# Weight sums, halves' sums and norms in other slots of a two-layer macaron kernel

**Profiler page.** The page is one execution under the profiler, slowest core; times in us unless marked ns, Lnnn a source line. Parts: engine busy times, 40 slices in busy tenths (PEclk is TensorE's granted clock), DMA queues, the critical chain, the costliest instruction groups (busy, mean ns, idle before and its releaser), DMA issues.

```text
span 2682.5 us, 37258 instructions; the slowest of 8 cores (2675.5 to 2682.5 us)
## 1 busy us (share of the span) xinstructions
PE 2496.9 (93%) x12164; PEld 1123.9 (42%) x12164; DVE 1767.3 (66%) x2491; ACT 822.6 (31%) x1410; POOL 244.8 (9%) x202
## 2 busy tenths in 40 slices
PE   6889999889999899998979999989999999899998
PEld 3334444344444344443334444434544444344443
DVE  5657886577776567785746777665244446577786
ACT  4213333454442223234322233342111121132332
POOL 0001121000000002220000111100000000011112
PEclk9999999999999999999989999999999999999999
DMA  8221223553345212214231231343011272312213
GB/s 198 45 43 33 39 48 59 103 99 58 62 72 87 47 25 48 40 35 67 50 55 32 40 56 32 63 82 60 9 32 32 42 125 39 51 28 49 48 25 126
DMA packets 208170, 153.02 MB, mean 57 GB/s; under 512 B 175472, under 2 KB 175600, under 8 KB 207984
## 3 DMA queue, kind: packets, MB, share of 16 engines
q0 software_dynamic: 30128, 90.19, 20.4%
q1 hardware_dynamic: 177856, 60.45, 11.3%
HBM read 189.41 MB, written 8.39 MB: 74 GB/s over the span
## 4 chain that ended last, share of the span: by engine, by line
PE 81%; DVE 8%; issue 4%; ACT 3%; DMA 2%; SPq 0%; DVEq 0%; ACTq 0%; POOLq 0%
PE P L406 38%; PE P L470 11%; PE P L524 7%; PE P L636 4%; PE P L818 4%; PE P L806 4%; DVE SS L1316 2%; PE P L365 2%; PE P L374 2%; PE P L783 2%; PE P L537 2%; PE P L651 1%; DVE U L1322 1%; PE P L762 1%; DVE U L1309 1%
## 5 line engine op out<-in xcount | busy, mean ns | idle before, releaser
L406 PE MATMUL P<-XT,U 128*128 128x512 bf16 x2784 | 686.4, 396 | 88.6 <-DVE U L1177 79.2
L406 PE MATMUL P<-U 128*128 128x512 bf16 x2088 | 501.0, 383 | 29.5 <-ACT P L899 25.6
L406 PEld LDWEIGHTS P<-XT,U 128*128 128x128 bf16 x2784 | 279.8, 101 | 450.1 <-issue 148.1
L470 PE MATMUL P<-U 128*128 128x512 bf16 x1512 | 339.5, 380 | 11.7 <-ACT P L899 6.5
L406 PEld LDWEIGHTS P<-U 128*128 128x128 bf16 x2088 | 202.3, 99 | 290.0 <-issue 71.5
L899 ACT ACTIVATE P<-P 128x512 f32<-128x512 f32 x246 | 143.1, 582 | 568.4 <-PE P L406 394.9
L524 PE MATMUL P<-U 128*128 128x512 bf16 x1344 | 293.5, 379 | 0.0
L1336 DVE TENSOR_TENSOR SS<-P,SS 128x512 f32<-128x512 f32 x174 | 120.4, 692 | 257.5 <-PE P L406 256.1
L1316 DVE TENSOR_TENSOR SS<-P,SS 128x1024 f32<-128x1024 f32 x174 | 212.8, 1223 | 58.5 <-PE P L406 58.1
L470 PEld LDWEIGHTS P<-U 128*128 128x128 bf16 x1512 | 145.4, 98 | 200.1 <-issue 38.2
L1177 DVE TENSOR_TENSOR U<-U 128x1024 bf16<-128x1024 bf16 x240 | 223.0, 933 | 1.3
(11 more groups left out here) (106 smaller groups left out, 2280.1 us busy)
## 6 DMA issues: line engine op xcount, KB each, us to landing
U<-gu_h POOLq DMA_DIRECT2D x96, 512.0 KB, 7.2
U<-dn_h POOLq DMA_DIRECT2D x16, 1536.0 KB, 12.9
R<-x SPq DMA_DIRECT2D x16, 512.0 KB, 10.5
y<-R SPq DMA_DIRECT2D x16, 512.0 KB, 3.3
U<-wk_h POOLq DMA_DIRECT2D x2, 1024.0 KB, 10.3
U<-wq_h POOLq DMA_DIRECT2D x2, 1024.0 KB, 10.2
U<-wv_h POOLq DMA_DIRECT2D x1, 2048.0 KB, 22.8
U<-wo_h POOLq DMA_DIRECT2D x1, 2048.0 KB, 17.6
```

The source lines that it names most:

```text
L406: m = e.matmul(out, u(w0 + dc * 128, 128), mov(dc), start=start and dc == 0, stop=stop and dc == 3, skip_group_check=True)
L470: m = e.matmul(out, u(sta(p), 128), u(mov(p), 512), start=start and p == 0, stop=p == 2, skip_group_check=True)
```

**Timings so far.**

- time, median of 3: 2684.53 us
- profiled execution: 2684.09 us, span 2682.5 us on the slowest core
- spans of the cores: 2675.5 to 2682.5 us, granted TensorE clock 0.976 to 0.978
- TensorE busy: 2496.9 us (93%)
- VectorE busy: 1767.3 us (66%)
- ScalarE busy: 822.6 us (31%)
- GpSimd busy: 244.8 us (9%)
- chain that ended last: PE 81%, DVE 8%, issue 4%, ACT 3%, DMA 2%

**Computes.**

```python
for l in (0, 1):                       # x: [8, 2048, 1024] f32
    x = x + 0.5 * ffn(layernorm(x), l)
    x = x + attn(layernorm(x), l)      # l=0: linear attention, softplus features, 16 heads
    x = x + 0.5 * ffn(layernorm(x), l) # l=1: softmax attention
# ffn: h = silu(x @ (wg/127).T) * (x @ (wu/127).T); h @ (wd/127).T, hidden 3072
```

**Modification.** On VectorE the weight sums are dealt out anew over the slots of the quads. None is left beside the down pairs, and the fifth sum for a p no longer stands in slot 3 of the quad before. On ScalarE the last two norms ahead of a quad are moved into it: one between the seeds and the first Silu, one between the two Silus. In the first pass the statistics of tiles 6 and 7 move from before the first unit to behind units 1 and 2. In the last group the sums of the halves (`dve_h`) begin one slot earlier. No arithmetic changes.

```diff
--- before.py
+++ after.py
@@ -906,15 +906,22 @@
             e.wait_ge(S[("a_ss", "v_hs")[n % 2]], k + 1)
         e.activation(SS[:, x:x + 512], pr[:, 0:512], AF.Copy, scale=scale).then_inc(S["a_c5"], 1)
 
-    def act_quad(e, w):
+    def act_quad(e, w, late):
+
         n, k = EI[w], QUAD[w[1:]]
         act_seed(e, w, 0, 1.0)
         act_seed(e, w, 1, 1.0)
+        if late:
+            act_rs(e, late - 1)
+            act_apply(e, late - 1)
         e.wait_ge(S["p_c"], n + 1)
         if k:
             e.wait_ge(S["v_hs"], k)
         e.activation(u(TMPS, 1024), lane_pair(w)[:, 0:1024], AF.Silu,
                      scale=INV127).then_inc(S["a_sc"], 1)
+        if late:
+            act_rs(e, late)
+            act_apply(e, late)
         e.wait_ge(S["v_gs"], k + 1)
         e.wait_ge(S["v_hc"], k + 1)
         e.activation(u(TMPS, 1024), SS[:, SXG:SXG + 1024], AF.Silu,
@@ -927,19 +934,23 @@
                 if i:
                     act_xev(e, i - 1, 6 + (i - 1) % 2)
             act_xev(e, 3, 7)
+        late = None
         for j, w in enumerate(RUNS[r]):
             if w[0] == "Q":
-                act_quad(e, w)
+                act_quad(e, w, late)
+                late = None
             elif w[0] == "S":
                 act_seed(e, w, 0, S_DOWN)
             elif w[0] == "U":
                 if j < (0, 4, 1)[r]:
                     continue
                 act_silu(e, w)
-                if r == 0 and j + 1 in (1, 6, 11):
-
+                if r == 0 and j in (0, 1):
+                    act_rs(e, 4 + 2 * j)
+                    act_rs(e, 5 + 2 * j)
+                if r == 0 and j in (5, 10):
                     for i in range(4):
-                        act_rs(e, {1: 4, 6: 8, 11: 12}[j + 1] + i)
+                        act_rs(e, {5: 8, 10: 12}[j] + i)
                 if r == 1 and j == 4:
                     act_rs(e, 47)
                 if r == 2 and j == 1:
@@ -950,6 +961,9 @@
             elif w[0] == "P" and w[2] == 3:
                 f, g, i = w[1:]
                 n = 16 * NORMS[f] + i
+                if RUNS[r][j + 1:j + 2] and RUNS[r][j + 1][0] == "Q":
+                    late = n
+                    continue
                 if RUNS[r][j - 1] == ("P", f, g, i - 1) and (f or i <= 13):
                     act_rs(e, n - 1)
                     act_apply(e, n - 1)
@@ -1222,78 +1236,90 @@
     def dve_beside_quad(e, f, g, q, p, slot):
 
 
-        h = (f, g, q, p - 1) if p else half_before(f, g, q) + (2,)
-        h = seven(*h[:3]) and not (g == 0 and q == 0 and p == 0)
         hq = (f, g, q, p - 1) if p else half_before(f, g, q) + (2,)
-        if h and slot == 0:
-            dve_h(e, *hq, 0)
-        elif h and slot == 1:
-            dve_h(e, *hq, 1)
-            dve_h(e, *hq, 2)
-            dve_h(e, *hq, 3)
-        five = ((0,), (1, 2, 3), (), (4,))[slot]
-        if g == 0 and f != 2:
-            for j in five:
-                if p < 2:
-                    dve_w(e, f, 0, p + 1, j)
-                else:
-                    dve_w(e, f, 1, 0, j)
-            if f == 0 and p < 2 and slot == 3:
-                dve_x(e, 0, 0, 3 + p)
-            return
-        three = ((), (0,), (1,), (2,))[slot]
-        if q == 0 and p == 0:
-            if f == 2 and g == 0:
-                for j in five:
-                    dve_w(e, 2, 0, 1, j)
-            else:
-                for j in three:
-                    dve_w(e, f, g, 1, j)
+        if seven(*hq[:3]) and not (g == 0 and q == 0 and p == 0):
+            for j in ((0,), (1, 2, 3), (), ())[slot]:
+                dve_h(e, *hq, j)
+        if f == 2 and g == 0 and q == 0:
+            dve_beside_third(e, p, slot)
+        elif f == 1 and g == 3 and q == 1 and p:
+            dve_before_third(e, p, slot)
+        elif g == 0 and f != 2:
+            dve_beside_first(e, f, p, slot)
+        elif q == 0 and p == 0:
+            for k, j in (((), ((1, 2), (1, 3)), ((1, 4),), ((2, 0), (2, 1)))[slot]):
+                dve_w(e, f, g, k, j)
         elif q == 0 and p == 1:
-            if f == 2 and g == 0:
-                for j in five:
-                    dve_w(e, 2, 0, 2, j)
-                if slot == 3:
-                    dve_x(e, 2, 1, 0)
-            else:
-                for j in three:
-                    dve_w(e, f, g, 2, 2 + j)
+            for j in ((), (2, 3), (4,), ())[slot]:
+                dve_w(e, f, g, 2, j)
         elif q == 0:
             if seven(f, g, 0):
-                for j in three:
+                for j in ((), (0, 1), (2,), (3,))[slot]:
                     dve_wd(e, f, g, j)
-            elif f == 2 and g == 0:
-                for j in ((1,), (2, 3), (), (4,))[slot]:
-                    dve_x(e, 2, 1, j)
         elif p == 0:
-            if seven(f, g, 0):
-                for j in ((), (3,), (4,), ())[slot]:
-                    dve_wd(e, f, g, j)
+            if seven(f, g, 0) and slot == 1:
+                dve_wd(e, f, g, 4)
         elif p == 1:
             if g < 3:
-                for j in three:
-                    dve_w(e, f, g + 1, 0, 2 + j)
-            elif f == 1:
-                for j in five:
+                for j in ((), (0, 1), (2,), (3,))[slot]:
+                    dve_w(e, f, g + 1, 0, j)
+        elif g < 3:
+            for k, j in ((), ((0, 4),), (), ((1, 0), (1, 1)))[slot]:
+                dve_w(e, f, g + 1, k, j)
+        elif f == 3 and slot == 3:
+            dve_h(e, f, g, q, p, 0)
+
+    def dve_beside_first(e, f, p, slot):
+
+        if p == 0:
+            for k, j in (((1, 0),), ((1, 1), (1, 2), (1, 3)), ((1, 4),), ((2, 0),))[slot]:
+                dve_w(e, f, 0, k, j)
+        elif p == 1:
+            if slot < 2:
+                for j in ((1,), (2, 3, 4))[slot]:
+                    dve_w(e, f, 0, 2, j)
+            else:
+                dve_w(e, f, 1, 0, slot - 2)
+        else:
+            for k, j in (((0, 2),), ((0, 3), (0, 4)), (), ((1, 0), (1, 1)))[slot]:
+                dve_w(e, f, 1, k, j)
+            if f == 0 and slot in (1, 2):
+                dve_x(e, 0, 0, 2 + slot)
+
+    def dve_before_third(e, p, slot):
+        if p == 1:
+            if slot < 3:
+                for j in ((0,), (1, 2, 3), (4,))[slot]:
                     dve_w(e, 2, 0, 0, j)
-                if slot == 3:
-                    dve_x(e, 2, 0, 0)
-        elif f == 1 and g == 3:
-            for j in ((1,), (2, 3), (), (4,))[slot]:
+            else:
+                dve_x(e, 2, 0, 0)
+        elif slot < 3:
+            for j in ((1,), (2, 3), (4,))[slot]:
                 dve_x(e, 2, 0, j)
+        else:
+            dve_w(e, 2, 0, 1, 0)
+            dve_w(e, 2, 0, 1, 1)
+
+    def dve_beside_third(e, p, slot):
+        if p == 0:
+            for k, j in (((1, 2),), ((1, 3), (1, 4)), ((2, 0),), ((2, 1),))[slot]:
+                dve_w(e, 2, 0, k, j)
+        elif p == 1:
+            for j in ((2,), (3, 4), (), ())[slot]:
+                dve_w(e, 2, 0, 2, j)
+            if slot == 3:
+                dve_x(e, 2, 1, 0)
+        else:
+            for j in ((1,), (2, 3), (4,), ())[slot]:
+                dve_x(e, 2, 1, j)
 
     def dve_beside_half(e, f, g, q, r):
 
-        if q == 0 and g < 3 and r >= 2:
-            dve_w(e, f, g + 1, 0, r - 2)
-        elif q == 1 and g < 3:
-            if r < 2:
-                dve_w(e, f, g + 1, 1, 3 + r)
-            else:
-                dve_w(e, f, g + 1, 2, r - 2)
-        elif (f, g, q) == (3, 3, 0) and r >= 2:
-            dve_h(e, 3, 3, 1, 2, 2 * r - 4)
-            dve_h(e, 3, 3, 1, 2, 2 * r - 3)
+        if (f, g, q) == (3, 3, 0) and r == 2:
+            dve_h(e, 3, 3, 1, 2, 1)
+            dve_h(e, 3, 3, 1, 2, 2)
+        elif (f, g, q) == (3, 3, 0) and r == 3:
+            dve_h(e, 3, 3, 1, 2, 3)
 
     def dve_quad(e, w, left):
         f, g, q, p = w[1:]
@@ -1387,6 +1413,9 @@
         if f == 0:
             if un <= 4:
                 dve_apply(e, 3 + un)
+            if un <= 2:
+                e.wait_ge(SX[5 + un], 16)
+                dve_stats(e, 5 + un)
             if 3 <= un <= 6 or 8 <= un <= 11:
                 i = un + (5 if un < 7 else 4)
                 e.wait_ge(SX[i], 16)
@@ -1441,7 +1470,7 @@
                 if i:
                     dve_apply(e, i - 1)
             dve_apply(e, 3)
-            for i in range(4, 8):
+            for i in range(4, 6):
                 e.wait_ge(SX[i], 16)
                 dve_stats(e, i)
         left = None
@@ -1463,10 +1492,6 @@
                          RUNS[r][j + 1:j + 2] == (("P", f, g, i + 1),))
                 if g == 0 and f != 2 and i < 8:
                     dve_beside_down(e, f, i)
-                elif i < 8 and i >= 4:
-                    dve_beside_half(e, f, g, 0, i - 4)
-                elif 8 <= i < 12:
-                    dve_beside_half(e, f, g, 1, i - 8)
             elif w[0] == "U":
                 dve_mult(e, w)
                 dve_beside_unit(e, w[1], UNIT[w[1:]] - FIRST_U[w[1]] + 1)
```

**Estimate beforehand.** TensorE, busy for 93% of the span, was taken to bound the kernel. Gains of 117 + 11 + 3 = 131 us from 2684.5 give 2554; some 8 us added for VectorE's slack make 2562 us, range 2540 to 2598.

**After the run.** The edit saved 5.1% of the run time.

The changed kernel takes 2545.89 us (median of 4 runs) where the kernel before takes 2683.54 us: ratio 0.9486, 95% interval 0.9464 to 0.9507, so 137.6 us or 5.1% less.

A forecast was written before the change was run, and what follows sets the result against it.

The forecast's parts named there:

- The main cause: 22 sites where a quad waits for its last weight sum behind the previous quad's final product: 79.2 us, 117 with restarts.
- The slow restarts: TensorE after each weight-sum gap: twelve matmuls take 4.42 us instead of 2.75, about 1.7 us more per gap.
- the named way to no gain: VectorE becomes the limiter, holding TensorE 1.4 us in each of 87 quads: 122 us come back, time about 2676 us.
- The 8 us added for it: Allowance for quads where two more sums ahead of the first product leave VectorE no slack: some 8 us.
- The norms' net: Four waits on ScalarE's seed shortened by holding back two norms: 27 us won, less what is given back, net 11 us.
- table loads: Ln and Silu alternate inside the quad, 1.28 us each way; second Silu about 2 us late, 4 x 2 = 8 us.
- late transpositions: Tiles 55 and 63 normed late, so VectorE's x sums or its slot 3 wait for transposes, about 4 us twice.
- The start: The first unit's product no longer waits for tiles 6 and 7; estimated 3 us of the 21.3 us behind L1096.

**Why the prediction was right, and which terms were mis-sized.**

**The main cause was named and sized rightly.** The forecast was that TensorE's 22 waits on the fifth weight sum, 79.2 us, would go, with about 1.7 us of slow matmuls behind each, 117 us in all. With nothing but the place of that sum changed, the kernel before took 2570.56 us instead of 2683.5 us, ratio 0.9577, or 113.5 us of the 137.6 us. In the trace the wait is gone and the affected stretches are 5.2 us shorter for each site; 5.3 us had been forecast. What held TensorE was the sum's place in VectorE's order, behind two adds and a product: in the kernel after, the next quad's twelve matmuls run beside the last add and the product.

**The slow restarts were real.** The busy times of the kernel before in two stretches on either side of such a gap (us, then each engine's busy time, the granted clock, the DMA share and GB/s):

```profile
302.00:309.00 7.00, 7.00 (x34) 3.12 (x33) 5.57 (x9) 1.38 (x2) 0.00 (x0) 1.00 1.06 173
313.00:318.00 5.00, 4.98 (x16) 1.97 (x17) 0.00 (x0) 1.59 (x3) 0.00 (x0) 0.66 0.00 0
```

TensorE was at the 2.4 GHz level (1.00) ahead of the gap, stood without work for 3.58 us, and began again at the 1.2 GHz level, so that the 5 us behind the gap have a mean of 0.66. The whole kernel's mean granted clock rose from 0.977 to 0.994 on the slowest cores. The Trainium skill, "TensorE: Matmul & The Clock Gate", Part 1, says that the slow state is the default and that activity releases it; this trace agrees, twelve matmuls taking 4.42 us behind the gap and 2.75 us elsewhere.

The forecast charged the slow restart to each gap, which holds for most but not for all: behind two of the 22 gaps on this core (2 to 4 of the 22 on the eight cores) the clock stayed up, and twelve matmuls took 2.75 us. One of the two, behind a gap of 3.59 us:

```profile
1722.00:1727.00 5.00, 4.77 (x23) 2.20 (x24) 0.69 (x1) 1.90 (x4) 0.00 (x0) 1.00 0.13 23
```

Behind others they took up to 5.28 us. What decides this is not shown; the mean over the sites came out near 1.7 us all the same.

**VectorE did not become the limiter.** This was the named way to no gain, 1.4 us for each of 87 quads. It cost nothing that can be read: the stretches of pairs take 220.2 us with up to five sums in a quad and 220.5 us when the sums stay beside the down pairs. The 8 us added for it should not have been there. The reverse holds too: VectorE's busy time fell by 57 us, its weight sums alone by 62 us, because a weight sum beside GpSimd's add of 2.35 us took 1.92 us and one alone takes 0.68 us, and this bought nothing. From the kernel before:

```profile
241.31 2.35 POOL L1727 TENSOR_TENSOR R<-SS,R 128x1024 f32<-128x1024 f32 x1 [2.42 <-DVE SS L1338]
...
242.28 1.92 DVE L1177 TENSOR_TENSOR U<-U 128x1024 bf16<-128x1024 bf16 x1
```

With the sums left beside the down pairs (223.0 us, 933 ns each) TensorE's waits on them vanished just the same. The Trainium skill, "SBUF — State Buffer", "SBUF: two separate sides", states that VectorE and GpSimd contend on a port they share; the 1.92 us against 0.68 us agrees.

**A term was missing: the x sums.** The prediction priced the waits on weight sums and on ScalarE, and left out 9.4 us of waits on the x subtraction that the same reordering moves. With the last sum of x one slot earlier as well as the fifth weight sum, the kernel took 2558.70 us, 11.9 us less than with the weight sum's move alone; two waits of 4.2 us went, each with its slow restart. This is more than half of the 16 us by which the forecast of 2562 us was too high.

**The norms' net was right partly by luck.** The forecast was that holding back the last two norms ahead of each of four quads gives 27 us back and costs 8 us for table loads and about 4 us twice for late transpositions, net 11 us. With ScalarE's change alone the kernel before took 12.2 us less. But a place where nothing goes wrong returned more than was forecast (6.6 and 5.7 us in the two stretches where one wait on ScalarE is all that changed, against a forecast of 6.8 us back less 2 us for table loads, 4.8 us), and the late transpositions cost more than 8 us (an estimated 12 us, the next paragraph); the two errors cancel. TensorE's wait on the seeds, ScalarE's eviction of a quad's first products, went from 25.6 to 7.8 us. Each deferral leaves a wait of up to 1.7 us on the seed, 1.3 us on the first Silu and 0.48 us on the next quad's seed; switching tables cost 1.28 us each time, with the next activation 0.01 us behind it. "What ACT_TABLE_LOAD costs" in the Trainium skill's "ScalarE: Activation LUTs" gives about 1283 ns for the load, with which this trace agrees, and 1380 ns more for a drain, of which it shows nothing at this place.

**The late transpositions were mis-sized one by one.** Two waits of about 4 us had been forecast. It was one, at tile 55, the last of the first half of the norm between the passes f = 1 and f = 2: its transposition took 12.71 us and held VectorE 9.53 us and TensorE 9.67 us, and the 8.2 us behind that have a mean granted clock of 0.65. Tile 63's came in time, in 3.0 us. With tile 55 normed early again the kernel took 2539.2 to 2539.9 us, the wait was gone and its stretch was 7.5 us shorter. So at this one place the change costs more than it returns: some 6 us net, which with the gain of some 6 us that such a place has otherwise makes the estimate of 12 us.

What the forecast lacked is that the later norm issues this transposition together with weight loads. Two of them were issued 0.16 and 0.7 us behind it, and it took four times the usual 3.1 us; with the norm early it took 3.2 us. In the traces of all six versions, eight cores each, none of the 2874 transpositions that had no weight load of GpSimd's queue in flight took over 5.5 us, and all 323 that took over 10 us had one. Not every one beside a load is slow (tile 59's had one issued 1.6 us behind it and took 3.0 us), and by what path a load delays a transposition no run tells.

**The start** gave back 3.1 us between the profiled cores, 3 us having been forecast from the move of two tiles' statistics. The versions without that move differ from the kernel before by 1.1 to 1.8 us there too, so only about half is the change's. The fifth weight sum and the x sums (125.3 us by their ratio) and the norms (12.2 us) add up to 137.5 of the 137.6 us. The interval of that ratio is 6 us either way, so that what is left for the statistics, the relief of the down pairs and the halves' sums together is nothing that these runs can measure.

**Open:** the two stretches with attention took 2.9 and 1.6 us longer after than before on the profiled cores, though TensorE's instructions there are the same. In the linear attention this lies within the spread of the cores (352.8 to 356.4 us before, 353.0 to 357.3 us after), so it is not shown to come from the change.

**What to carry to other kernels.**

When an engine waits for an operation of another, look at what stands in that engine's queue ahead of the operation that releases it: a 0.7 us sum behind two adds and a product held the matmuls 3.6 us, and moving it one slot brought four fifths of what a diff of some 240 lines gained. Price such a wait with its slow restart (here 1.7 us beside 3.6 us), and read every row of the waits whose producer the edit moves, the small ones too. Before an operation is put off because its engine is late, follow its result through the DMA to its next reader, and see which other transfers start at the new time: beside two weight loads the landing took 12.7 us where 3.1 us is usual, and the operation of VectorE that waited for it held all behind it.

**What the runs showed of the hardware that was not expected.**

- An SBUF transposition by DMA took 10 to 15 us where the middle is 3.1 us only with a weight load of GpSimd's queue in flight (all 323 of over 10 us), and never over 5.5 us without one (2874 of them). The same tile's took 3.4 us or 12.7 us by when its norm was made.
- Behind gaps of the same 3.6 us TensorE's clock mostly fell (means of 0.50 to 0.74 over the next 5 us) and in 2 to 4 of 22 cases on each core did not (1.00).
- Relieving VectorE of 57 us of busy time left TensorE's pair stretches at 220.2 us against 220.5 us.
